# A graph network kernel on Trainium2: 64 look-ups issued in the prologue, edge scores by TensorE

**Trace summary.** One profiled execution on the slowest core, in us unless ns is written; L12 is line 12 of the kernel. 1 busy time (PEld: TensorE's weight loads), 2 busy tenths in 40 slices (PEclk: granted clock), 3 DMA queues, 4 the chain that ended last, 5 costly groups with the idle time before them and its releaser, 6 DMA issues. The chain is left out here.

```text
span 5067.3 us, 107533 instructions
## 1 busy us (share of the span) xinstructions
PE 3921.8 (77%) x23992; PEld 2869.7 (57%) x23992; DVE 3812.1 (75%) x14850; ACT 3449.9 (68%) x11317; POOL 3019.2 (60%) x2914
## 2 busy tenths in 40 slices
PE   2999999566997799994998974997876676665554
PEld 1666766344775455773555752444766565665554
DVE  5899999676998787897886966997758787444433
ACT  0899999554886576894776863887878787333332
POOL 2888888475552122761224462887757676767777
PEclk9999999787998899997999997998999899997666
DMA  1556666587997576994777984675766665543332
GB/s 62 164 185 198 200 194 190 177 283 250 348 351 254 175 242 207 350 363 155 241 240 240 336 298 144 226 226 169 232 203 209 190 208 185 156 146 116 93 100 70
DMA packets 606698, 1061.18 MB, mean 209 GB/s; under 512 B 109736, under 2 KB 130874, under 8 KB 606508
## 3 DMA queue, kind: packets, MB, share of 16 engines
q1 hardware_dynamic: 524780, 920.61, 53.1%
q0 software_dynamic: 81728, 138.51, 10.6%
HBM read 608.75 MB, written 453.92 MB: 210 GB/s over the span
## 5 line engine op out<-in xcount | busy, mean ns | idle before, releaser
L2534 POOL DMA_INDIRECT got_c<-table,src_row x980 | 931.5, 951 | 387.8 <-issue 292.9
L1428 POOL DMA_INDIRECT src_got_s<-table,src_row x588 | 554.6, 943 | 439.1 <-issue 93.5
L2566 PE MATMUL bank<-pick_c,got_c 128*128 128x128 f32 x1960 | 334.0, 324 | 360.1 <-DMA got_c<-table,src_row 293.0
L2076 PE MATMUL bank<-w_all,dt_m 128*128 128x512 f32 x1176 | 568.7, 600 | 34.7 <-DMA dt_m<-delta_t 33.1
L2566 PEld LDWEIGHTS bank<-pick_c,got_c 128*128 128x128 f32 x1960 | 289.6, 227 | 402.1 <-issue 245.8
L2050 POOL TENSOR_TENSOR part_m<-part_m,half_sum_m 128x512 f32<-128x512 f32 x98 | 158.7, 1619 | 580.7 <-DVE half_sum_m L2283 580.7
L1601 ACT ACTIVATE z_s<-z_s,shift_s,dev_s 128x128 f32<-128x128 f32 x1080 | 443.9, 485 | 2.5 <-DVE shift_s L1739 1.3
L791 PEld LDWEIGHTS bank<-w_mean,ht 128*128 128x128 f32 x2352 | 312.1, 193 | 142.9 <-issue 142.9
L2590 PE MATMUL bank<-w_c,agg_c 128*128 128x128 f32 x1960 | 367.9, 313 | 5.6 <-ACT agg_c L2711 5.3
L2711 ACT COPY agg_c<-bank 128x512 f32<-128x512 f32 x245 | 142.6, 582 | 328.3 <-DVE bank L1914 280.2
L788 PE MATMUL bank<-bias,first_row 128*128 128x512 f32 x588 | 321.9, 629 | 38.0 <-ACT ht L851 14.3
(11 more groups left out here) (352 smaller groups left out, 11913.3 us busy)
## 6 DMA issues: line engine op xcount, KB each, us to landing
table<-rows SPq DMA_DIRECT2D x294, 256.0 KB
x_s<-table SPq DMA_DIRECT2D x270, 256.0 KB
x_c<-table SPq DMA_DIRECT2D x245, 256.0 KB
table<-z_s SPq DMA_DIRECT2D x196, 256.0 KB
table<-z_c SPq DMA_DIRECT2D x196, 256.0 KB
table<-mid_s SPq DMA_DIRECT2D x172, 256.0 KB
own_rows_s<-table SPq DMA_DIRECT2D x147, 256.0 KB
pick_t_s<-picks_t SPq DMA_DIRECT2D x147, 256.0 KB
```

The lines of the kernel that those rows point to most:

```text
L1428: nc.gpsimd.indirect_dma_start(out=src_got[r][:, g, :], out_offset=None, in_=tables[l].rows, in_offset=bass.IndirectOffsetOnAxis(ap=src_ro ...
L2076: nc.tensor.matmul(b_h[k % n_h][:, :], dt[b.slot][:, k, :], w_all[:, l, :, :].rearrange("p h d -> p (h d)"), start=True, stop=True).then_i ...
L2534: nc.gpsimd.indirect_dma_start(out=got[r][:, g, :], out_offset=None, in_=t_in.rows, in_offset=bass.IndirectOffsetOnAxis(ap=src_row[:, t:t ...
L2566: ins = nc.tensor.matmul(b_sum[r][:, k * P:(k + 1) * P], got[b.slot][:, k, :], pick[r][:, k, :], start=k == 0, stop=sage, skip_group_check ...
```

**Old kernel.**

- time, median of 3 runs: 5069.83 us
- profiled execution, its own time: 5069.27 us
- span of the profile: 5067.3 us
- busy PE / PEld / DVE / ACT / POOL: 77 / 57 / 75 / 68 / 60%
- mean granted TensorE clock: 0.91
- `edge_structure`, from the start of the span to the first load of the next stage: 0 to 58.06 us
- `layer_weights`, to the first instruction of `node_chain`: 58.06 to 93.69 us
- look-ups of `first_slots`, first to last start: 956.6 to 1204.0 us

**Computes.**

```python
x = jax.nn.relu(node_features @ W0 + b0)
for l in range(N_LAYERS):
    ew = (edge_attr @ We[l] + be[l]).mean(-1)
    ...
    logits = jax.nn.leaky_relu(a_s[src] + a_d[dst] + ew[:, None], NEG_SLOPE)
    ...
```

**Patch.** In the two prologue stages GpSimd issues 36 and 28 of the 196 look-ups into a buffer `early_x` of 64 tiles. `first_slots` reads its first 16 batches from there and looks up the other 33 into the four buffers as before, without three of the waits between the look-ups. The edge attributes arrive turned, 64 x 512 a batch, in four buffers instead of two, and TensorE multiplies each tile of them (64 x 128, stationary) with the three mean weight columns `w_edge`; VectorE copies the 12 results of a batch from PSUM into `ew`. `wrow`, its four VectorE operations and its matmuls in `edge_structure` go. TensorE's loop over batches is unrolled in full.

```diff
+        def gather_early(lo, hi):
+            for t in range(lo, hi):
+                nc.gpsimd.indirect_dma_start(
+                    out=early_x[:, t, :], out_offset=None, in_=io["x"],
+                    in_offset=bass.IndirectOffsetOnAxis(ap=dst_node[:, t:t + 1], axis=0)).then_inc(gathered_early, 16)
 ...
 # edge_structure, gpsimd
+                        pool.wait_ge(dst_in, 16)
+                        pool.wait_ge(loaded, 16 * n_load)
+                        gather_early(0, early_from[0])
 # edge_structure, tensor
-                        for k in range(3):
-                            ins = nc.tensor.matmul(bank[3][:, k * DE:(k + 1) * DE], wb[:, k, :],
-                                                   ident[0:DE, 0:DE], start=True, stop=True)
 # edge_structure, vector
-                        st(nc.vector.tensor_reduce(wbar[:, :], wet[:, :, :], AX.X, ALU.add))
-                        for k in range(3):
-                            st(nc.vector.tensor_scalar(wb[:, k, :], ones[0:DE, :], wbar[:, k:k + 1], 1.0 / D, ALU.mult, ALU.mult))
 ...
-                        st(nc.vector.tensor_copy(wrow[:, :, :].rearrange("p a b -> p (a b)"), bank[3][:, 0:3 * DE]))
+                        st(nc.vector.tensor_reduce(w_edge[:, :], wet[:, :, :], AX.X, ALU.add))
+                        st(nc.vector.tensor_scalar(w_edge[:, :], w_edge[:, :], 1.0 / D, None, ALU.mult))
 # layer_weights
+                    @block.gpsimd
+                    def _(pool):
+                        gather_early(early_from[0], early_from[1])
 # first_slots, sync
-                                hold(sp, ea_prod, b.count(1, -1))
+                                hold(sp, ew_made, b.count(1, -3))
 ...
-                                sp.dma_start(ea[r][:, :, :].rearrange("p g e -> p (g e)"),
-                                             io["ea"][:, bass.ds(b.batch() * (GB * DE), GB * DE)]).then_inc(ea_in[r], 16)
+                                v = io["ea_turned"].rearrange("(b f) e -> b f e", f=DE)[bass.ds(b.batch(), 1), :, :]
+                                sp.dma_start(ea[r][:, :], v.rearrange("a f e -> (a f) e")).then_inc(ea_in[r], 16)
 # first_slots, gpsimd
-                        for b in range(nb):
+                        for b in range(n_head, nb):
                             r = b % 4
-                            if b > 3:
+                            if b > n_head + 3:
                                 pool.wait_ge(x_turned, b - 3)
                             for g in range(GB):
                                 t = b * GB + g
-                                if b > 5 and g == 1:
-                                    pool.wait_ge(ht_made, b - 4)
-                                elif b > 5 and g == 2:
-                                    pool.wait_ge(rows_made, b - 5)
-                                elif b > 5 and g == 3:
-                                    pool.wait_ge(pick_t_made, b - 4)
 # first_slots, tensor
+                        pe.wait_ge(gathered_early, 16 * early_from[2])
+                        def raw_rows(b):
+                            if b.batch() < n_head:
+                                return early_x[:, b.batch() * GB:(b.batch() + 1) * GB, :]
+                            pe.wait_ge(gathered[b.slot], 64 * ((b.batch() - n_head) // 4 + 1))
+                            return x[b.slot]
+                        def edge_product(b):
+                            pe.wait_ge(ea_in[b.slot], b.ring4(16))
+                            hold(pe, ew_read, b.count(1, -1))
+                            for g in range(GB):
+                                at_g = 3 * g
+                                ins = nc.tensor.matmul(bank[5 + b.half][:, at_g:at_g + 3], ea[b.slot][:, g * P:(g + 1) * P], w_edge[:, :],
+                                                       start=True, stop=True)
+                            ins.then_inc(ew_made, 1)
 ...
                                 ins.then_inc(x_turned, 1)
+                                edge_product(b)
 ...
-                        skewed(pe, nb, 2, step, 4)
+                        skewed(pe, nb, 2, step, 64)
 # first_slots, vector
-                                dve.wait_ge(ea_in[r], b.ring(16))
-                                for k in range(3):
-                                    ins = nc.vector.tensor_tensor(prod[:, k, :, :], ea[r][:, :, :],
-                                                                  wrow[:, k:k + 1, :].to_broadcast([P, GB, DE]), ALU.mult)
-                                ins.then_inc(ea_prod, 1)
 ...
-                                nc.vector.tensor_reduce(ewc[:, :, :], prod[:, :, :, :], AX.X, ALU.add).then_inc(ea_sum, 1)
 ...
-                                nc.vector.tensor_copy(ew[:, :, bass.ds(b.batch() * GB, GB)], ewc[:, :, :]).then_inc(ea_used, 1)
+                                made = bank[5 + b.half][:, 0:3 * GB].rearrange("p (g k) -> p k g", k=3)
+                                nc.vector.tensor_copy(ew[:, :, bass.ds(b.batch() * GB, GB)], made).then_inc(ew_read, 1)
 # program
+        early_from = (36, 64, 64)
+        early_x = raw_early.enter_context(nc.sbuf_tensor("early_x", [P, early_from[2], D], F32))
```

More of the change, by code:

```diff
@@ L179, in program @@
         meta = sb("meta", [P, n_tiles, 12])
-        wrow = sb("wrow", [P, 3, DE])
+        w_edge = sb("w_edge", [DE, 3])
         be1 = sb("be1", [P, 3])
@@ L322, in edge_structure @@
                 wet = s("wet", [DE, 3, D])
-                wbar = s("wbar", [DE, 3])
-                wb = s("wb", [DE, 3, P])
                 bem = s("bem", [P, 3, D])
@@ L329, in edge_structure @@
                     "loaded", "chain", "to_pe", "turned", "map_out", "iotas"))
-                n_load = 13
+                n_load = 12
                 with nc.Block() as block:
@@ L333, in _ @@
                     def _(sp):
-                        sp.dma_start(dst_node[:, :], io["dst_part"]).then_inc(loaded, 16)
+                        sp.dma_start(dst_node[:, :], io["dst_part"]).then_inc(dst_in, 16)
                         v = io["dst3"]
@@ L392, in _ @@
                                                       ident[0:rq, 0:rq])
-                        ins.then_inc(turned, 1)
-                        cnt[0] += 1
-                        pe.wait_ge(to_pe, cnt[0])
-                        for k in range(3):
-                            ins = nc.tensor.matmul(bank[3][:, k * DE:(k + 1) * DE], wb[:, k, :],
-                                                   ident[0:DE, 0:DE], start=True, stop=True)
                         ins.then_inc(turned, 1)
@@ L492, in _ @@
                         st(nc.vector.tensor_copy(parts(dst_row[:, :]), bank[7][:, 0:2 * rq].rearrange("p (j q) -> p j q", j=2)))
-                        st(nc.vector.tensor_reduce(wbar[:, :], wet[:, :, :], AX.X, ALU.add))
-                        for k in range(3):
-                            st(nc.vector.tensor_scalar(wb[:, k, :], ones[0:DE, :], wbar[:, k:k + 1], 1.0 / D, ALU.mult, ALU.mult))
-                        dve.sem_inc(to_pe, 1)
-                        cnt[0] += 1
-                        dve.wait_ge(turned, cnt[0])
-                        st(nc.vector.tensor_copy(wrow[:, :, :].rearrange("p a b -> p (a b)"), bank[3][:, 0:3 * DE]))
+                        st(nc.vector.tensor_reduce(w_edge[:, :], wet[:, :, :], AX.X, ALU.add))
+                        st(nc.vector.tensor_scalar(w_edge[:, :], w_edge[:, :], 1.0 / D, None, ALU.mult))
                         st(nc.vector.tensor_reduce(be1[:, :], bem[:, :, :], AX.X, ALU.add))
@@ L1040, in first_slots @@
                 gathered = [ctx.enter_context(nc.semaphore(f"gathered_raw{r}")) for r in range(4)]
+                now_key = pairs("now_key", (P, GB))
                 scores = [c.enter_context(nc.sbuf_tensor(f"slot_scores{r}", [P, P], F32)) for r in range(4)]
[L1042 to L1045, removed]
+                ea = [c.enter_context(nc.sbuf_tensor(f"slot_ea{r}", [DE, GB * P], F32)) for r in range(4)]
                 x_turned, xt_made, h_made, hidden_made, ht_made, h_turned, rows_made = (sem(x) for x in (
@@ L1048, in first_slots @@
                 picks_turned, pick_t_made, tails_in, tails_out = (sem(x) for x in ("picks_turned", "pick_t_made", "tails_in", "tails_out"))
-                sc_made, sc_out, key_read, pick_made, ea_prod, ea_sum, ea_used, sp_pace = (sem(x) for x in (
-                    "sc_made", "sc_out", "key_read", "pick_made", "ea_prod", "ea_sum", "ea_used", "sp_pace"))
+                sc_made, sc_out, key_read, pick_made, ew_made, ew_read, sp_pace = (sem(x) for x in (
+                    "sc_made", "sc_out", "key_read", "pick_made", "ew_made", "ew_read", "sp_pace"))
+                ea_in = [sem(f"ea_in{r}") for r in range(4)]
                 stored, ht_stored, pick_stored, pick_t_stored = ([sem(f"{x}{r}") for r in range(4)] for x in (
@@ L1053, in first_slots @@
                 sc_stored = [sem(f"sc_stored{r}") for r in range(4)]
-                ea_in = [sem(f"ea_in{r}") for r in range(2)]
```

(29 more changed lines are left out.)

**Predicted.** GpSimd's look-ups were taken to hold the pass; 17 batches at 4.6 us and 29 at 5.05 gave 225 us against 247, about 22 won, less 1 to 2 in the prologue: 5048 us, between 5030 and 5066.

**Effect.** Change in run time: -0.43%.

The changed kernel took 5050.58 us (median of 6 runs, 5042.17 to 5054.16) against 5070.3 us for the kernel before on the same chip: ratio 0.9957, 95% interval 0.9944 to 0.9970. The profiled execution took 5052.05 us, with a span of 5049.9 us and a mean granted clock of 0.913.

What follows compares the result with a forecast made beforehand.

Steps and rivals of the forecast that it cites:

- not 81: First-slots pass: taking out 16 batches of look-ups at 5.05 us is not worth the full 81 us.
- The time of a batch whose rows lie ready: First-slots pass: r, the time of a batch that waits for no row, taken as 4.6 us.
- the bound of 1.9: TensorE in the pass: four added products, two passes each at 0.24 us, cost up to 1.9 us a batch.
- The other bound: DMA engines in the pass: at full share a batch would take 0.85 x 5.05 = 4.3 us.
- The formula: First-slots pass: 17 r + 29 x 5.05, with r = 4.6: 1 + 78 + 146 = 225 us against 247.
- the 22 forecast: First-slots pass: 225 us against 247, about 22 us won.
- the prologue is nearly neutral: Prologue stages: early look-ups fit beside VectorE's list and the second stage's loads; only 1 to 2 us given back.
- The forecast alternative of a slower kernel: Pass: products cost their full 1.9 us, 5.27 us a batch, pass 258 us, about 5081 us; slower by over 0.2%: 0.07.

**Why the prediction was right, and where it was not.**

The forecast was 5048 us (5030 to 5066) against 5050.58 measured. Two terms were off and one held by luck: the pass gained 3 us more than forecast, the prologue cost 7 us that were put at about nothing, and these cancel in part.

**The cause.** Before, GpSimd held the pass: it issued its 196 look-ups in 247 us, while TensorE waited 102.9 us for their rows. With 64 of them issued in the prologue the pass is 25.3 us shorter (237.35 against 262.65 us); of this a start 6.5 us later and 1.4 us elsewhere are paid back. That the look-ups do it is shown by both halves of the change run alone: look-ups moved, scores left on VectorE, 5033.2 us; scores by TensorE, look-ups not moved, 5064.7 us against 5071.4 before, with the pass at 261.9 us.

**Why 25 us and not 81.** The prediction said that the 16 early batches are not worth 5 us each, since GpSimd can run only four ahead and then waits until TensorE has used up the early rows. That held: GpSimd waited 57.1 us, in one piece of 53.8. With 16 early look-ups instead of 64 the pass was already 16.7 of the 25.3 us shorter and the kernel took 5052.2 us. Beyond the fourth, an early batch wins only the difference between 5.0 us and what TensorE needs for it. The next twelve brought 8.6 us, 0.7 each, in an execution whose first five batches ran at half clock for longer (below).

**The time of a batch whose rows lie ready.** The prediction took 4.6 us. The 16 took 73.3 us, 4.58 each, but that they agree is luck, as it is a mean of two clocks: about 7.1 us at a granted clock of 0.50 (first transposes at 974.36 and 981.44 us) and 3.85 at 1.00 (993.01, 996.86, 1000.72). The products of a batch are 1.86 us of it at half clock and 1.05 at full; the bound of 1.9 was right for the first only. The other bound, 4.3 us for the DMA engines at full share, was none: it counted the look-ups' own traffic, and from 1000 to 1020 us, with no look-up issued beside it, a batch kept these engines busy for 0.73 of 3.85 us, 2.8 us. The formula counted one batch too many at 4.6 us, as batch 16 is released as soon as its transposes are done: first transpose to last look-up took 221 us and not 225. This is about the 3 us by which the pass gained more than the 22 forecast.

**The step that failed: "the prologue is nearly neutral".** It cost 7.2 us at the start of the next long stage. VectorE's first list ended 1.9 us earlier (forecast 2.6). But that stage's last look-up ended at 56.18 us and the next stage began at 60.0, 3.8 us later, where a stage that ends with VectorE's list begins 1.0 us after it. The second stage ended the same way, 3.4 us after its last look-up. The prediction had the look-ups end at 54.5 and, 35 us into the second stage, about 93 us; they ended at 56.2 and 97.5, the last 28 taking 36.9 us. Above all it had taken their end for the end of the stage. The second stage's loads were 2.1 us later, forecast 1 to 2. With 56 early look-ups instead of 64, ending before VectorE's list in both stages, `node_chain` began at 94.0 us instead of 100.9 and the kernel took 5040.9 us.

**What the scores on TensorE cost.** The prediction counted them against the time of a ready batch and did not ask what the pass would be without them. With the look-ups moved and the scores left on VectorE the pass took 223.9 us, 13.4 less, and the kernel 5033.2 us. With the products made twice the kernel took 5099.8 us, its pass 48.6 us longer. So the products are not hidden once rows lie ready: TensorE then works without a pause. But the 13.4 us are not the price of the products in each of 16 batches. This is how the batches whose rows lay ready went, in one profiled execution of each kernel; the last column is a mean over the following eleven batches, or nine with 56 early look-ups:

| kernel | clock rose to 1.00 after | first five batches | each one after them |
|---|---|---|---|
| changed | 27 us | 30.6 us | 3.88 us |
| look-ups moved, scores left on VectorE | 10 us | 18.2 us | 3.75 us |
| changed, three of four products of these batches left out | 12 us | 20.1 us | 3.95 us |
| changed, 16 early look-ups | 13 us | 24.0 us | |
| changed, 56 early look-ups | 14 us | 24.3 us | 4.09 us |
| changed, products made twice | 17 us | 33.1 us | 5.66 us |

At full clock the products made a batch only 0.13 us longer, since with the scores on VectorE that engine set the time (busy 19.06 of 20 us). Almost all of the difference lies in the first five batches, most of them at half clock, where the products are 1.86 us of a batch and TensorE waited 3.5 us for the first edge attributes. And about 6 of the 12 us there go with a clock that rose 27 us into the pass in this execution, where the kernels with 16 and 56 early look-ups and the same products had it after 13 and 14 us. The forecast alternative of a slower kernel, 5.27 us a batch for the whole pass because TensorE holds it, is near what the kernel with doubled products became (5.55 over its last 32 batches).

```profile
core 0: us, PE busy (x) PEld busy (x) DVE busy (x) ACT busy (x) POOL busy (x), PEclk, DMA share, GB/s
986.40:990.40 4.00, 4.00 (x26) 2.96 (x24) 1.72 (x7) 2.73 (x5) 0.00 (x0) 0.56 0.45 169
...
956.60:960.60 4.00, 4.00 (x24) 2.41 (x24) 3.93 (x16) 2.67 (x6) 3.01 (x3) 0.71 0.64 213
...
967.80:971.80 4.00, 4.00 (x23) 3.12 (x22) 0.96 (x4) 2.27 (x5) 3.09 (x4) 0.78 0.56 174
```

These are the windows in which the clock rose: in the changed kernel, with the scores left on VectorE, and with 56 early look-ups.

**Open.** In the profiled execution of the changed kernel the clock stayed at 0.50 until about 990 us, with TensorE busy throughout from 967. Whether that is chance, and how the other five executions went, is not known. A sooner rise does not reach the end whole: with 56 early look-ups the first five batches were 6.3 us shorter and the pass 0.9 us. Why the kernel's time fell by 17.4 us with the scores left on VectorE, where the pass explains 13.4, is open too.

The Trainium skill, TensorE: Matmul & The Clock Gate, section LDWEIGHTS, says that a weight load costs by its columns, not by its contraction rows. The trace agrees: at full clock (1005 to 1030 us) a load of 64 x 128 took 187 ns on average and one of 128 x 128, of the turned rows, 188; the loads overlap, and the eight of 64 x 128 in a batch took 0.96 us, 120 ns each. The page's formula gives an estimate of 107 ns for 128 columns. So three moving columns cost nearly nothing and the four turned tiles as stationary operands cost nearly all of the 1.05 us.

**What to carry to other kernels.**

Work moved ahead of a stage is worth its own time only while the engine that did it stays the limit. As soon as it runs out of buffers and waits, each further piece is worth the difference between two rates; here 16 early look-ups brought two thirds of what 64 did. Leave asynchronous work enough time before a barrier, about 4 us here. Ask of a change in two parts what each does to the engine that the other makes the limit: the scores cost nothing while GpSimd held the pass, but the look-ups alone took the kernel to 5033 us and both together to 5051. And split such a cost by stretches of equal clock before putting it down to a rate: here it lay in the first batches and not in the steady ones.

**What the runs showed of the hardware.**

- After its last look-up a stage needed 3.4 to 3.8 us to end, against 0.9 to 1.0 us after a last VectorE instruction.
- A look-up takes GpSimd 0.94 us, but more beside VectorE's operations with two inputs: 1.15 us beside the 512-element products, 2.31 us beside the product over 1536 elements. Beside a scaling of 1536 elements, with one input, one took 1.29 us, and beside a reduction of as many 0.94. The Trainium skill, GPSIMD Engine Reference, section Key points, says that GpSimd shares its SBUF interfaces with VectorE and contends with its operations in a 2-port performance mode or with two inputs. The trace agrees for two inputs:

```profile
80.92 1.15 POOL L306 DMA_INDIRECT early_x<-in_x_dram,dst_node  x1 [0.30 <-issue]
...
86.19 1.76 DVE L627 TENSOR_TENSOR w_all<-w_all,head_av 128x1536 f32<-128x1536 f32 x1
86.46 2.31 POOL L306 DMA_INDIRECT early_x<-in_x_dram,dst_node  x1 [0.30 <-issue]
```

- TensorE busy without a gap did not hold the full clock: with the products doubled it was granted 0.83 to 0.86 over 177 us in which it never waited, while in the changed kernel 46.2 busy of 50 us had 0.97. Nor did unbroken work raise it at once: in the changed kernel it was 0.50 from 967.1 to 989.9 us, all of them busy.
- The edge attributes' first load was waited for: TensorE sat idle 3.5 us at the start of the pass.
